# A 512-feature GRU and leaky unit, batch 2: the chains of the steps in two halves, the projection between Z and H

**Trace summary.** How to read it: one execution, slowest core, us unless ns; L and a number is a source line. 1 busy time by engine, 2 the same in 40 slices (tenths; PEclk the granted TensorE clock), 3 DMA queues, 4 the chain that set the end, 5 groups by cost and what they waited for, 6 DMA issues and landing times. The chain is left out here.

```text
span 10590.4 us, 655847 instructions
## 1 busy us (share of the span) xinstructions
PE 9892.1 (93%) x306958; PEld 8414.1 (79%) x306959; DVE 4657.3 (44%) x19169; ACT 2422.3 (23%) x11035; POOL 313.4 (3%) x739
## 2 busy tenths in 40 slices
PE   6777789999999889999999889999999899999999
PEld 4444589898889779999899778989898777777776
DVE  3333335555555345555555245555555233333333
ACT  1111112222222112222222122222222111111111
POOL 0000000000000000000000000000000000000000
PEclk9999999999999999999999999999999999999999
DMA  2011350000000530000000710000000800000000
GB/s 92 28 36 36 112 229 5 5 5 5 5 5 5 199 136 5 5 5 5 5 5 5 283 51 5 5 5 5 5 5 22 312 9 6 8 7 6 7 6 14
DMA packets 107472, 447.79 MB, mean 42 GB/s; under 512 B 14977, under 2 KB 64129, under 8 KB 79714
## 3 DMA queue, kind: packets, MB, share of 16 engines
q1 hardware_dynamic: 71138, 379.08, 9.2%
q10 hardware_dynamic: 28672, 12.60, 0.4%
q0 software_dynamic: 5120, 16.78, 0.4%
HBM read 360.11 MB, written 48.30 MB: 39 GB/s over the span
## 5 line engine op out<-in xcount | busy, mean ns | idle before, releaser
L122 PE MATMUL bank<-weights,h_gru 128*2 128x128 f32 x131072 | 4041.7, 274 | 121.6 <-DVE h_gru L732 115.3
L122 PEld LDWEIGHTS bank<-weights,h_gru 128*2 128x2 f32 x131072 | 3465.5, 111 | 436.5 <-DVE h_gru L732 269.0
L122 PE MATMUL bank<-weights,h_leaky 128*2 128x128 f32 (+1 forms) x65536 | 2183.0, 273 | 230.4 <-ACT h_leaky L618 229.7
L122 PE MATMUL bank<-weights,rh_run 128*2 128x128 f32 (+1 forms) x65536 | 2195.2, 274 | 33.9 <-DVE rh_run L715 13.0
L122 PEld LDWEIGHTS bank<-weights,h_leaky 128*2 128x2 f32 (+1 forms) x65536 | 1760.2, 97 | 527.0 <-ACT h_leaky L618 516.3
L122 PEld LDWEIGHTS bank<-weights,rh_run 128*2 128x2 f32 (+1 forms) x65536 | 1614.5, 97 | 571.9 <-DVE rh_run L715 561.8
L713 DVE STREAM_TRANSPOSE r_t_run<-bank 128x128 f32<-128x128 f32 x2048 | 650.2, 317 | 1174.8 <-PE bank L122 1174.7
L738 DVE STREAM_TRANSPOSE l_t_run<-bank 128x128 f32<-128x128 f32 x2048 | 649.8, 317 | 636.2 <-PE bank L122 513.1
L730 DVE STREAM_TRANSPOSE h_t_run<-bank 128x128 f32<-128x128 f32 x2048 | 649.9, 317 | 623.2 <-PE bank L122 616.7
L613 ACT ACTIVATE l_gate_and_h_run<-l_t_run 128x8 f32<-128x8 f32 x2048 | 444.6, 217 | 1798.2 <-DVE l_t_run L738 1798.2
L610 ACT ACTIVATE cand_and_keep_run<-h_t_run 128x8 f32<-128x8 f32 x2048 | 443.0, 216 | 1686.8 <-DVE h_t_run L730 1686.8
(11 more groups left out here) (157 smaller groups left out, 4192.3 us busy)
## 6 DMA issues: line engine op xcount, KB each, us to landing
weights<-in_w_key SPq DMA_DIRECT2D x64, 2048.0 KB, 11.1
weights<-in_w_value SPq DMA_DIRECT2D x64, 2048.0 KB, 12.4
ada_w_run<-in_w SPq DMA_DIRECT2D x16, 1024.0 KB
xin_run<-expert_in SPq DMA_DIRECT2D x256, 48.0 KB, 9.5
expert_out<-yo_run ACTq DMA_DIRECT2D x256, 48.0 KB, 6.9
weights<-in_wg SPq DMA_DIRECT2D x12, 1024.0 KB, 16.2
weights<-in_ug SPq DMA_DIRECT2D x12, 1024.0 KB, 21.9
expert_in<-zeros_run SPq DMA_DIRECT2D x16, 576.0 KB
```

The lines of the kernel that those rows point to most:

```text
L122: last = pe.matmul(bank[32 * j:32 * j + m, 0:P], states[:, q, :], w[:, q, j * P:(j + 1) * P], start=False, stop=(q == KC - 1), tile_positi ...
```

**Starting point.**

- time, median of 3 runs: 10591.53 us (10587.18 to 10595.39)
- profiled execution: time, span: 10592.15 us, 10590.4 us
- TensorE busy (matmul): 9892.1 us, 93%
- TensorE busy, us 4200 to 4800 (joint): 596.61 of 600 us
- VectorE busy, ScalarE busy: 4657.3 us (44%), 2422.3 us (23%)
- granted TensorE clock, mean of the span: 0.984
- one joint step (R of one to R of the next): 4000.35 to 4004.33 us: 3.98 us
- one solo GRU step: 9800.47 to 9804.43 us: 3.96 us
- one solo leaky step: 1203.65 to 1205.89 us: 2.24 us

**Task.**

```python
# leaky unit, one step
gate = jax.nn.sigmoid(h @ Wh.T + z_t @ Wz.T + b)
h_new = jnp.tanh(h * leak + gate * z_t)
...
# GRU, one step
z = jax.nn.sigmoid(xzt + h @ U_z + vz)
r = jax.nn.sigmoid(xrt + h @ U_r + vr)
hh = jnp.tanh(xht + r * h @ U + vh)
h_new = (1.0 - z) * h + z * hh
```

**Patch.** The four 128-feature chunks of an operand are treated as two halves. R, H and the product of the solo leaky unit wait for each half of their states by itself; transposes, activations, the multiply and the scans behind them are issued once for each half (64 columns of the bank, 4 elements a row). Z's chain and the leaky unit in joint spans stay whole. The GRU's states lie in memory by halves. In joint spans the projection stands between Z and H.

```diff
+ALL = slice(0, KC)
+HALVES = (slice(0, KC // 2), slice(KC // 2, KC))
+
+
+def at(ring, n, c=ALL):
+
+    return ring[:, c, B * n:B * n + B]
...
+def by_half(t):
+
+    return t.rearrange("p (f c) b -> p f c b", f=2)
+
+
+def one_of_pairs(pairs, e):
+
+    return pairs.rearrange("p (f b c e) -> p f c b e", f=2, b=B, e=2)[:, :, :, :, e]
+
+
+def first(pairs):
+    return one_of_pairs(pairs, 0)
+
+
+def second(pairs):
+    return one_of_pairs(pairs, 1)
+
+
+def gru_pairs(ring, f, n):
+
+    return ring.rearrange("p (f n x) -> p f n x", f=2, x=S)[:, f, n, :]
+
+
+def gru_states(ring, f):
+
+    return ring.rearrange("p (f n c e) -> p f c n e", f=2, c=KC // 2, e=2)[:, f, :, :, 1]
+
+
+def gru_state(ring, n):
+
+    return ring.rearrange("p (f n b c e) -> p f c n b e", f=2, b=B, c=KC // 2, e=2)[:, :, :, n, :, 1]
+
+
+def as_they_lie(pairs):
+
+    return pairs.rearrange("p (f x e) -> p f x e", f=2, e=2)[:, :, :, 1]
+
+
+def gru_as_they_lie(ring, n):
+
+    return ring.rearrange("p (f n x e) -> p f n x e", f=2, x=S // 2, e=2)[:, :, n, :, 1]
+
+
+def squares(t, c):
+
+    return t[:, 32 * c.start:32 * c.stop]
+
+
+def some_pairs(t, n, f=None):
+
+    return t[:, 2 * S * n:2 * S * n + 2 * S] if f is None else t[:, 2 * S * n + S * f:2 * S * n + S * f + S]
...
-def matvec(pe, bank, w, states):
+def matvec(pe, bank, w, states, chunks=ALL):
 
 
     m = states.shape[2]
-    for q in range(KC):
+    for q in range(KC)[chunks]:
         for j in range(NG):
-            last = pe.matmul(bank[32 * j:32 * j + m, 0:P], states[:, q, :], w[:, q, j * P:(j + 1) * P],
+            last = pe.matmul(bank[32 * j:32 * j + m, 0:P], states[:, q - chunks.start, :], w[:, q, j * P:(j + 1) * P],
                              start=False, stop=(q == KC - 1), tile_position=(0, 32 * j), skip_group_check=True)
     return last
...
+            def next_inputs(i, p, s):
+                g, q = s // KC, s % KC
+                if g in gates:
+                    if s == 0:
+                        pe.wait_ge(xp_g_in, i * 2 + p + 2)
+                    if s == L * KC:
+                        pe.wait_ge(xp_l_in, i * 2 + p + 2)
+                    if q == 0:
+                        pe.wait_ge(const_in[g], i * 2 + p + 2)
+                    project(pe, bank[g][1 - p], w_in[g], inputs(g, 1 - p), q)
+
             for i in range(NI):
                 for u in range(U):
                     st = i * U + u
                     p, s = u // G, u % G
 
                     if with_g:
-                        pe.wait_ge(g_h, st + 1)
-                        matvec(pe, bank[R][p], k.ug[:, R], second(k.h_gru[:])[:, :, state_window(u)]).then_inc(r_ps, 1)
-                        matvec(pe, bank[Z][p], k.ug[:, Z], second(k.h_gru[:])[:, :, state_window(u)]).then_inc(z_ps, 1)
+                        for c, half in enumerate(HALVES):
+                            pe.wait_ge(g_h, n_g * st + c + 1)
+                            last = matvec(pe, bank[R][p], k.ug[:, R], gru_states(k.h_gru[:], c)[:, :, state_window(u)], half)
+                        last.then_inc(r_ps, 1)
+                        for c, half in enumerate(HALVES):
+                            last = matvec(pe, bank[Z][p], k.ug[:, Z], gru_states(k.h_gru[:], c)[:, :, state_window(u)], half)
+                        last.then_inc(z_ps, 1)
                     elif with_l:
-                        pe.wait_ge(l_h, st + 1)
-                        matvec(pe, bank[L][p], k.wh, k.h_leaky[:, :, state_window(u)]).then_inc(l_ps, 1)
+                        for c, half in enumerate(parts_l):
+                            pe.wait_ge(l_h, n_l * st + c + 1)
+                            last = matvec(pe, bank[L][p], k.wh, k.h_leaky[:, half, state_window(u)], half)
+                        last.then_inc(l_ps, 1)
+
+                    if with_l and with_g:
+                        next_inputs(i, p, s)
 
                     if with_g:
-                        pe.wait_ge(rh_ready, st + 1)
-                        matvec(pe, bank[H][p], k.ug[:, H], rh[:, :, 0:B * (s + 1)]).then_inc(h_ps, 1)
+                        for c, half in enumerate(HALVES):
+                            pe.wait_ge(rh_ready, n_g * st + c + 1)
+                            last = matvec(pe, bank[H][p], k.ug[:, H], rh[:, half, 0:B * (s + 1)], half)
+                        last.then_inc(h_ps, 1)
                     if with_l and with_g:
                         pe.wait_ge(l_h, st + 1)
                         matvec(pe, bank[L][p], k.wh, k.h_leaky[:, :, state_window(u)]).then_inc(l_ps, 1)
 
-                    g, q = s // KC, s % KC
-                    if g in gates:
-                        if s == 0:
-                            pe.wait_ge(xp_g_in, i * 2 + p + 2)
-                        if s == L * KC:
-                            pe.wait_ge(xp_l_in, i * 2 + p + 2)
-                        if q == 0:
-                            pe.wait_ge(const_in[g], i * 2 + p + 2)
-                        project(pe, bank[g][1 - p], w_in[g], inputs(g, 1 - p), q)
+                    if not (with_l and with_g):
+                        next_inputs(i, p, s)
...
                     if with_g:
-                        act.wait_ge(pre_r, st + 1)
-                        act.activation(gr[:], turned(tr, s), ACT.Sigmoid).then_inc(r_gate, 1)
+                        for c, half in enumerate(HALVES):
+                            act.wait_ge(pre_r, n_g * st + c + 1)
+                            act.activation(gr[:, half, :], turned(tr, s, half), ACT.Sigmoid).then_inc(r_gate, 1)
                         act.wait_ge(pre_z, st + 1)
-                        act.activation(second(times_g[:]), turned(tz, s), ACT.Sigmoid).then_inc(z_gate, 1)
+                        act.activation(second(times_g[:]), by_half(turned(tz, s, ALL)), ACT.Sigmoid).then_inc(z_gate, 1)
                     if s % KC == KC - 1:
                         g = (s + 1) // KC % 4
                         if g in gates:
                             begin(g, p if s == G - 1 else 1 - p)
                     if with_g:
-                        act.wait_ge(pre_h, st + 1)
-                        act.activation(first(add_g[:]), turned(th, s), ACT.Tanh).then_inc(cand, 1)
+                        for c, half in enumerate(HALVES):
+                            act.wait_ge(pre_h, n_g * st + c + 1)
+                            act.activation(first(add_g[:])[:, c], turned(th, s, half), ACT.Tanh).then_inc(cand, 1)
                     if with_l:
-                        act.wait_ge(l_pre, st + 1)
-                        act.activation(first(add_l[:]), turned(tl, s), ACT.Sigmoid).then_inc(l_gate, 1)
-                        act.wait_ge(l_summed, st + 1)
-                        if s == 0:
-
-                            act.wait_ge(l_added, i * 2 + p + 1)
-                        act.activation(at(k.h_leaky, u + 1), second(up[:]), ACT.Tanh).then_inc(l_h, 1)
+                        for c, part in enumerate(parts_l):
+                            act.wait_ge(l_pre, n_l * st + c + 1)
+                            if with_g:
+                                act.activation(first(add_l[:]), by_half(turned(tl, s, part)), ACT.Sigmoid).then_inc(l_gate, 1)
+                            else:
+                                act.activation(first(add_l[:])[:, c], turned(tl, s, part), ACT.Sigmoid).then_inc(l_gate, 1)
+                        for c, part in enumerate(parts_l):
+                            act.wait_ge(l_summed, n_l * st + c + 1)
+                            if s == 0 and c == 0:
+
+                                act.wait_ge(l_added, i * 2 + p + 1)
+                            if with_g:
+                                act.activation(by_half(at(k.h_leaky, u + 1)), second(up[:]), ACT.Tanh).then_inc(l_h, 1)
+                            else:
+                                act.activation(at(k.h_leaky, u + 1, part), second(up[:])[:, c], ACT.Tanh).then_inc(l_h, 1)
...
                     if with_g:
-                        h = second(pairs_at(k.h_gru, before))
                         dve.wait_ge(r_ps, st + 1)
-                        dve.transpose(tr[:], bank[R][p][:, 0:P]).then_inc(pre_r, 1)
-                        dve.wait_ge(r_gate, st + 1)
-                        dve.tensor_tensor(at(rh, s), gr[:], h, ALU.mult).then_inc(rh_ready, 1)
+                        for half in HALVES:
+                            dve.transpose(squares(tr, half), squares(bank[R][p], half)).then_inc(pre_r, 1)
+                        for c, half in enumerate(HALVES):
+                            dve.wait_ge(r_gate, n_g * st + c + 1)
+                            dve.tensor_tensor(at(rh, s, half), gr[:, half, :], gru_state(k.h_gru[:], before)[:, c], ALU.mult).then_inc(rh_ready, 1)
                         dve.wait_ge(z_ps, st + 1)
                         dve.transpose(tz[:], bank[Z][p][:, 0:P]).then_inc(pre_z, 1)
                     if with_l:
-                        dve.wait_ge(l_h, st + 1)
```

(56 more changed lines are left out.)

**Forecast.** The prediction took TensorE as almost full in joint steps and waiting for states in solo spans; gains of 115, 77 and 38 us, together 230 us, gave 10360 us, range 10250 to 10470 us.

**After the run.** Run time went down by 1.7%.

The changed kernel took 10417.49 us in the median (10411.07 to 10418.32, 4 runs) beside 10593.38 us (10587.18 to 10595.39) for the kernel before: a ratio of 0.9834, 95% interval 0.9817 to 0.9851, so 1.7% or 176 us less. The profiled executions have spans of 10409.3 and 10590.4 us, 181.1 us apart.

| stretch | before, us | after, us | change |
|---|---|---|---|
| solo leaky steps (511 periods) | 1137.3 | 1090.1 | -47.2 |
| joint steps (3 x 511 periods) | 2032.8 + 2032.2 + 2033.4 | 2013.2 + 2015.5 + 2011.8 | -57.9 |
| solo GRU steps (511 periods) | 2018.7 | 1933.1 | -85.6 |
| all between them (experts, start, end) | 1336.0 | 1345.6 | +9.6 |

What follows compares the result with a forecast made beforehand.

Steps and rivals of the forecast that it cites:

- Solo leaky steps, forecast 38 us: Solo leaky spans: one halved chain a step, 512 x 0.075 us = 38 us less; TensorE's 0.31 us of waiting leaves room.
- Solo GRU steps, forecast 77 us: Solo GRU span: R and H chains both halved, 512 steps x 0.15 us = 77 us less.
- the term of the chain: Each halved chain: first half about 0.075 us sooner, 0.067 us from the half transpose, some 0.01 us from the other operations.
- Moving the projection gains nothing alone: Joint steps: the move fills the 0.22 us hole before H and opens one as large behind the leaky product.
- The second half comes in time: Halved chains: second half about 0.16 us behind the first, while TensorE has 16 matmuls, 0.44 us, so no waiting.
- the way to a slower kernel: Queueing on VectorE and ScalarE makes second halves over 0.44 us late, stopping 3072 products: about 10900 us; chance of slower 0.05.
- Joint steps, forecast 115 us: Joint spans: only the H chain counts, 1536 steps x 0.075 us = 115 us less.
- The R chain there is hidden by the moved projection: Joint steps, R to H: the projection fills the 0.22 us wait for r*h, so R's halved chain adds no gain.
- the sum of 230 us: Whole kernel: joint steps 115 us, solo GRU steps 77 us and solo leaky steps 38 us, together 230 us less.

**Why the prediction was right, and where a step missed.**

The prediction said 10360 us, 230 us less; the kernel took 10417.49 us, 176 us less, inside the range of 10250 to 10470. The main cause of the outcome is the one it named: the first half of each chain comes sooner, since a transpose of 64 columns takes 229 ns and one of 128 columns 317 ns. With only the halves, and the projection left at the end of the step, the ratio to the kernel before was 0.9741 in one measurement and 0.9836 in another; with only the move of the projection it was 1.0012. So the halves made all of the gain. In the traces, 47 us of it lie in the solo leaky steps, 86 us in the solo GRU steps and only 58 us in the three times as many joint steps.

That the time fell inside the range is in part luck. The joint steps gave half of what was forecast, the solo steps 18 us more than forecast, and how much the joint steps give changes from measurement to measurement, for a reason that the prediction did not have: the supply of TensorE's instructions. The same program gained 251 us elsewhere (10317.22 beside 10567.94 us).

**Solo leaky steps, forecast 38 us: 47.2 us. Solo GRU steps, forecast 77 us: 85.6 us.** The mechanism was right, the term of the chain a little small. It was estimated at 0.075 us with a half transpose of 250 ns, worked out from a 128-column transpose out of a PSUM bank and a 384-column one that reads no bank. It is 229 ns; (317 - 229) / 64 = 1.4 ns a column. Measured was 0.092 us for each leaky chain (47.2 / 511) and 0.084 us for each of the two GRU chains (85.6 / 1022).

**Moving the projection gains nothing alone.** Right: with the move alone the kernel took 10579.35 us beside 10565.44 us, and in the middle joint span 163.1 us of waiting for h stood where 139.5 us of waiting for r*h had been.

**The second half comes in time.** Right: the second scan ends 0.13 us behind the first (two scans of 175 ns span 0.30 us), and no product waited in its middle for a half. So the way to a slower kernel, second halves over 0.44 us late, did not come up. (Its price of 10900 us added the stops to the time of the kernel before; added to the forecast of 10360 us, 3072 stops of 0.1 us give 10670 us.)

**Joint steps, forecast 115 us: 57.9 us. This is the step that missed.** It took what H's chain (transpose, tanh and scan up to the next R) gains as the gain of every joint step, and put nothing in for TensorE's own irregularities. In the median step it nearly holds: from the first matmul of H to that of the next R the time fell from 1.982 to 1.880 us, 0.102 us, and the whole step from 3.959 to 3.891 us, which over 1536 steps is 104 us. Three things were taken back:

- From R to H the step grew from 1.973 to 1.997 us in the median. "The R chain there is hidden by the moved projection" is true, but TensorE's own work there is a little longer than the wait that it replaced. That is some 0.02 us a step, 32 us in all.
- TensorE stood in the middle of products, waiting for no engine. Such gaps end 1.0 to 1.75 us after a 16 KiB block of its instructions has landed, in all 282 cases, and in all 94 of the kernel before. In one joint span that waiting rose from 6.8 to 27.2 us. Between H and the next R, the steps with a gap cost 39.7 us over the median, 5.3 us before.
- In other steps, without a gap, H's result came later, mostly by 0.10 us: 38.3 us over the median, 6.2 us before. Half of the runs of such steps begin right behind a gap; what makes them is open.

So 0.102 us a step (157 us) in the medians of H to R, less 32 us for the longer R to H, less 66 us since the mean of H to R now stays further above its median (0.051 us, 0.008 before; the last two points, in about equal parts), is within a microsecond or two the 58 us measured.

That the gaps belong to the instruction stream is shown in three ways. They keep the same distance to the landing of a block, and lie in the same 80 of every 256 instructions of the stream, in the kernel before too. With 8 more instructions a joint step, waits on a semaphore long reached, and the same work on VectorE and ScalarE, there were 859 gaps and the kernel took 10833.17 us beside 10565.44 us (part of this is the waits' own time). And the changed kernel itself, measured three times, took 10417, 10439 and 10317 us; its gaps were 282, 380 and 38, and the share of instruction blocks that took over 1.3 us to fetch was 19, 18 and 11%. The last is a correlation only: in the first of these, two thirds of the gaps followed a block that took no more than 1.3 us. The whole difference between these times but for some 10 us lies in the joint spans. With few gaps a joint step took 3.881 us, and the sum of 230 us would have been near the mark. The kernel before changed by 0.5% between these measurements, the halved one by 1.2%.

What stays open: whether the move costs anything once the halves are there. With a slow fetch the two orders were equal (10439 and 10445 us on one chip); with a fast fetch they were measured on different chips, 10317 beside 10568 us and 10291 beside 10565 us, and the intervals overlap (0.9737 to 0.9794, 0.9725 to 0.9757). By the trace a joint step is 3.881 us with the move and 3.863 us without, 28 us in all. Also open is what makes the supply of instructions worse in one measurement than in another (the later ones were on three different chips, each measured once), and the 9.6 us that the stretches between the recurrent spans grew by.

**What to carry to other kernels.**

When a serial chain of small operations feeds the next product, cut it where the operation has a cost per element that matters (here the transpose out of the bank, 317 to 229 ns), and let the engine behind it begin with the first half; operations on a few elements hardly shrink (scan 192 to 175 ns), so the gain is about one term. In a stretch where an engine is nearly full, moving work from one hole to another only moves the wait: add up the work between each pair of waits first. And when an engine approaches a stream without holes, compare the mean step with the median one, and look at "issue" in its waits and at the instruction queue in the DMA view: unrolled short matmuls (13.7 ns an instruction here) can outrun their own fetch.

**What the runs showed of the hardware that was not expected.**

- TensorE can starve for instructions in the middle of an unrolled product: gaps of up to 0.5 us beyond the normal distance in a run of matmuls with no semaphore in it, each ending 1.0 to 1.75 us after a block of 16384 bytes has landed (48 more blocks came for 12288 more instructions, so a block is 256). At full pace 256 instructions last 256 / 64 x 0.873 us = 3.5 us (a leaky product of 64 instructions took 0.873 us), and the blocks themselves took 0.88 to 1.40 us each (5th to 95th percentile in the kernel before and the changed one).
- The fetch differs from one measurement to another, and a kernel near this limit with it: one program took 10317 us on one chip and 10439 us on another, another program 10291 and 10445 us. Whether it is the chip was not separated.
- Two matmul calls on two of TensorE's four column groups delayed the product behind them as long as four calls on four: 1.343 us in the median from the first of them to the transpose of that product, in either kernel.
- Two half transposes one behind the other span 0.38 us, hardly more than one whole transpose of 0.32 us, and two activations of 4 elements a row 0.34 us where one takes 0.21 us: the second is started while the first runs.
